# The next layer's value and output matrices joined within the feed-forward, a shorter FP4 rounding, and one wait on a transfer dropped

### What is the reference?

```python
def attn_layer(x, Wqkv, qs, ksc, Wo):           # DIM 128, HEADS 16, DIM_HEAD 64, WINDOW 32
    qkv = x @ Wqkv
    q, k, v = jnp.split(qkv, 3, -1)
    ...
    out = local_attention(q, k, v)
    out = out.transpose(0, 2, 1, 3).reshape(b, n, INNER)
    return out @ Wo
...
def ffn_layer(x, g, bln, W1, b1, W2, b2):       # 128 -> 2 * 341 -> 128
    ...
    hg = xn @ W1 + b1
    a, gate = jnp.split(hg, 2, -1)
    return a * jax.nn.gelu(gate, approximate=False) @ W2 + b2
for i in range(DEPTH):                          # DEPTH 6
    x = attn_layer(shift_tokens(x), Wqkv[i], q_scale[i], k_scale[i], Wo[i]) + x
    x = ffn_layer(shift_tokens(x), ln_g[i], ln_b[i], W1[i], b1[i], W2[i], b2[i]) + x
...
_GRID = jnp.array([0.0, 0.5, 1.0, 1.5, 2.0, 3.0, 4.0, 6.0], dtype=jnp.float32)
_MID = jnp.array([0.25, 0.75, 1.25, 1.75, 2.5, 3.5, 5.0], dtype=jnp.float32)
def fp4_quant_dequant(x):                       # blocks of 16 along the last axis
    scale = jnp.max(jnp.abs(xb), axis=-1, keepdims=True) / 6.0
    scale = jnp.maximum(scale, jnp.float32(1e-12))
    xn = xb / scale
    idx = jnp.searchsorted(_MID, jnp.abs(xn))
    q = _GRID[idx] * jnp.sign(xn) * scale
```

### What does the change do?

The joining block is kept for the first layer alone, ahead of the loop. For the next layer, the feed-forward transposes W_v in two pieces of four (after sequences 1 and 2) and multiplies it with W_o in four pieces of four heads (after sequences 3 to 6); each piece goes through the bank `psT` and is copied out by DVE, and the next transposition of tokens into `psT` waits for that copy. The products with `scl` that build `tab` move behind the feed-forward's loop on GpSimd. The last sequence's `shift_tokens` before the feed-forward no longer waits for its transfers; the reader of that data has a wait of its own. In the FP4 rounding, the comparisons with 0.25, 0.75, 1.25 and 1.75 give way to two roundings by adding and subtracting a large constant, and a minimum; the same is done in the helper `fp4` for the three weight matrices.

```diff
@@ -876,8 +876,9 @@
             sp.dma_start(dst[:, :, 0:64], src[:, b, 1:5, 0:64]).then_inc(n, 16)
             sp.dma_start(dst[1:P, :, 64:128], src[0:P - 1, b, 1:5, 64:128]).then_inc(n, 16)
             sp.dma_start(dst[0:1, :, 64:128], src[P - 1:P, b, 0:4, 64:128]).then_inc(n, 16)
-            sp.wait_ge(n, so_far)
-            sp.sem_inc(S["passed"], 1)
+            if so_far is not None:
+                sp.wait_ge(n, so_far)
+                sp.sem_inc(S["passed"], 1)
 
         def load_feed_forward(sp, l):
             n = S["f_loaded"]
@@ -902,38 +903,34 @@
                 for b in range(2):
                     shift_tokens(sp, xs[:, b], XF, b, "xs_loaded", 48 * b + 48)
 
+        with nc.Block() as block:
+            @block.tensor
+            def _(pe):
+                for j in range(8):
+                    m = nc.tensor.transpose(psQ[:, j * P:(j + 1) * P], wv[:, j * P:(j + 1) * P], ident[:])
+                m.then_inc(S["wv_turned"], 2)
+                pe.wait_ge(S["wvT_ready"], 2)
+                for h in range(LH):
+                    r = slice(64 * (h % 2), 64 * (h % 2) + 64)
+                    tgt = (psK if h % 2 else psU)[:, (h // 2) * P:(h // 2 + 1) * P]
+                    m = nc.tensor.matmul(tgt, wvT[r, h // 2, :], wo[r, h // 2, :], start=True, stop=True)
+                m.then_inc(S["uw_summed"], 4)
+
+            @block.vector
+            def _(v):
+                v.wait_ge(S["wv_turned"], 2)
+                nc.vector.tensor_copy(PT[:, 1, :], psQ[:]).then_inc(S["wvT_ready"], 2)
+                v.wait_ge(S["uw_summed"], 4)
+                uv = uw[:].rearrange("p (a two) g c -> p two a g c", two=2)
+                nc.vector.tensor_copy(uv[:, 0], psU[:].rearrange("p (g a c) -> p a g c", g=4, a=2))
+                nc.vector.tensor_copy(uv[:, 1], psK[:].rearrange("p (g a c) -> p a g c", g=4, a=2)).then_inc(S["uw_ready"], 4)
+
+            @block.gpsimd
+            def _(g):
+                for k in range(4):
+                    nc.gpsimd.tensor_tensor(tab[:, k], trig[:, k], bcast(scl[:, k // 2, :], 1, 4), ALU.mult).then_inc(S["scl_tab"], 1)
+
         with nc.Fori(0, LAYERS) as l:
-            with nc.Block() as block:
-
-                @block.tensor
-                def _(pe):
-                    for j in range(8):
-                        m = nc.tensor.transpose(psQ[:, j * P:(j + 1) * P], wv[:, j * P:(j + 1) * P], ident[:])
-                    m.then_inc(S["wv_turned"], 1)
-                    pe.wait_ge(S["wvT_ready"], l + 1)
-                    for h in range(LH):
-                        r = slice(64 * (h % 2), 64 * (h % 2) + 64)
-                        tgt = (psK if h % 2 else psU)[:, (h // 2) * P:(h // 2 + 1) * P]
-                        m = nc.tensor.matmul(tgt, wvT[r, h // 2, :], wo[r, h // 2, :], start=True, stop=True)
-                    m.then_inc(S["uw_summed"], 1)
-
-                @block.vector
-                def _(v):
-                    v.wait_ge(S["wv_turned"], l + 1)
-                    nc.vector.tensor_copy(PT[:, 1, :], psQ[:]).then_inc(S["wvT_ready"], 1)
-                    v.wait_ge(S["uw_summed"], l + 1)
-                    uv = uw[:].rearrange("p (a two) g c -> p two a g c", two=2)
-                    nc.vector.tensor_copy(uv[:, 0], psU[:].rearrange("p (g a c) -> p a g c", g=4, a=2))
-                    nc.vector.tensor_copy(uv[:, 1], psK[:].rearrange("p (g a c) -> p a g c", g=4, a=2)).then_inc(S["uw_ready"], 1)
-
-                @block.gpsimd
-                def _(g):
-                    for k in range(4):
-                        nc.gpsimd.tensor_tensor(tab[:, k], trig[:, k], bcast(scl[:, k // 2, :], 1, 4), ALU.mult).then_inc(S["scl_tab"], 1)
-
-
-
-
             count = lambda b, j: l * 32 + b * 4 + (j + 2)
             seq = lambda b: l * B + b + 1
             moved = lambda b, j, n: (b + (j + n) // 4, (j + n) % 4)
@@ -949,7 +946,7 @@
 
                     def before_feed_forward(b):
                         sp.wait_ge(S["x_added"], count(b, 3) + 1)
-                        shift_tokens(sp, xsA[:, b], XA, b, "xa_loaded", shifted(b))
+                        shift_tokens(sp, xsA[:, b], XA, b, "xa_loaded", shifted(b) if b + 1 < B else None)
 
                     before_attention(2, 0)
                     for b in range(4):
@@ -1296,13 +1293,39 @@
                                 m = nc.tensor.matmul(o, Hh[0:114, b % 2, k, j * P:(j + 1) * P], w2[0:114, k, :], start=(k == 0), stop=(k == 2))
                         m.then_inc(S["f_out"], 1)
 
+                    def turn_values(b, n):
+                        if n == 0:
+                            pe.wait_ge(S["w_loaded"], l * (16 * 5) + 16 * 10)
+                        pe.wait_ge(S["f_xnT"], seq(b + 1) + 1)
+                        for k in range(4):
+                            m = nc.tensor.transpose(psT[:, k * P:(k + 1) * P], wv[:, (4 * n + k) * P:(4 * n + k + 1) * P], ident[:])
+                        m.then_inc(S["wv_turned"], 1)
+
+                    def join_values(b, n):
+                        two, part = n // 2, n % 2
+                        r = slice(64 * two, 64 * two + 64)
+                        pe.wait_ge(S["wvT_ready"], l * 2 + 4)
+                        pe.wait_ge(S["f_xnT"], seq(b + 1) + 1)
+                        for k in range(4):
+                            hp = 4 * part + k
+                            m = nc.tensor.matmul(psT[:, k * P:(k + 1) * P], wvT[r, hp, :], wo[r, hp, :], start=True, stop=True)
+                        m.then_inc(S["uw_summed"], 1)
+
                     turn_x(seq(0))
                     for b in range(B):
                         up(b)
                         if b + 1 < B:
+                            if b in (2, 3):
+                                pe.wait_ge(S["wvT_ready"], l * 2 + b + 1)
+                            if b >= 4:
+                                pe.wait_ge(S["uw_ready"], l * 4 + b + 1)
                             turn_x(seq(b + 1))
                         if b > 0:
                             down(b - 1)
+                        if b in (1, 2):
+                            turn_values(b, b - 1)
+                        if b in (3, 4, 5, 6):
+                            join_values(b, b - 3)
                     down(B - 1)
 
                 @block.scalar
@@ -1361,6 +1384,16 @@
                             m = nc.vector.scalar_tensor_tensor(out=Hh[0:FC[k], b % 2, k, :], in0=banks[k][0:FC[k], :], scalar=b1[0:FC[k], k:k + 1], in1=G[0:FC[k], k, :], op0=ALU.add, op1=ALU.mult)
                         m.then_inc(S["f_h"], 1)
 
+                    def keep_turned(n):
+                        v.wait_ge(S["wv_turned"], l * 2 + n + 3)
+                        nc.vector.tensor_copy(PT[:, 1, 512 * n:512 * n + 512], psT[:]).then_inc(S["wvT_ready"], 1)
+
+                    def keep_joined(n):
+                        two, part = n // 2, n % 2
+                        uv = uw[:].rearrange("p (a two) g c -> p two a g c", two=2)
+                        v.wait_ge(S["uw_summed"], l * 4 + n + 5)
+                        nc.vector.tensor_copy(uv[:, two, :, 2 * part:2 * part + 2, :], psT[:].rearrange("p (g a c) -> p a g c", g=2, a=2)).then_inc(S["uw_ready"], 1)
+
                     normalise(0)
                     for b in range(B):
                         if b + 1 < B:
@@ -1368,6 +1401,10 @@
                         gated(b)
                         if b > 0:
                             add(b - 1)
+                        if b in (1, 2):
+                            keep_turned(b - 1)
+                        if b in (3, 4, 5, 6):
+                            keep_joined(b - 3)
                     add(B - 1)
 
                 @block.gpsimd
@@ -1376,6 +1413,9 @@
                         g.wait_ge(S["f_xn"], seq(b))
                         g.wait_ge(S["f_rstd0"], seq(b) + 1)
                         nc.gpsimd.tensor_tensor(rs[:], ve[:], mhalf[:, 0:4], ALU.pow).then_inc(S["f_rstd"], 1)
+                    g.wait_ge(S["w_loaded"], l * (16 * 5) + 16 * 10)
+                    for k in range(4):
+                        nc.gpsimd.tensor_tensor(tab[:, k], trig[:, k], bcast(scl[:, k // 2, :], 1, 4), ALU.mult).then_inc(S["scl_tab"], 1)
         with nc.Block() as block:
             @block.sync
             def _(sp):
@@ -2414,10 +2454,14 @@
 QSTEPS = 12
 DOWN = ((0, 128), (128, 128), (256, 96))
 
+HALVES = 1.5 * 2 ** 22
+ODD_HALVES = HALVES + 0.5
+
+
 def fp4(nc, v, step, src, out, t, signs_of, signs_ready):
...
@@ -2427,13 +2471,12 @@
     signs_of()
     step(nc.vector.scalar_tensor_tensor(out=ab, in0=xn, scalar=-1.0, in1=xn, op0=ALU.mult, op1=ALU.max))
     nc.vector.tensor_scalar(hi, ab, 5.0, 2.0, ALU.is_gt, ALU.mult)
-    step(nc.vector.tensor_scalar(lo, ab, 0.25, None, ALU.is_gt))
+    nc.vector.tensor_scalar(lo, ab, HALVES, HALVES, ALU.add, ALU.subtract)
+    step(nc.vector.tensor_scalar(odd, ab, ODD_HALVES, ODD_HALVES, ALU.add, ALU.subtract))
```

(33 more changed lines are left out.)

### Where does the old version spend its time?

The page is one execution under the profiler, slowest core; times in us unless marked ns, Lnnn a source line. Parts: engine busy times, 40 slices in busy tenths (PEclk is TensorE's granted clock), DMA queues, the critical chain, the costliest instruction groups (busy, mean ns, idle before and its releaser), DMA issues. The chain is left out here.

```text
span 6056.3 us, 158309 instructions
## 1 busy us (share of the span) xinstructions
PE 4845.4 (80%) x66736; PEld 2886.7 (48%) x66736; DVE 4297.9 (71%) x6416; ACT 2312.6 (38%) x3178; POOL 3100.3 (51%) x1867
## 2 busy tenths in 40 slices
PE   4899689988998899889988998899846956852567
PEld 2556445544554455445544554455434644531345
DVE  4455389967996799679967997799742655525995
ACT  1344345534553455345534553455310422211232
POOL 4730067736773677357745774577433225773111
PEclk8899899999999999999999999999965977765665
DMA  3000000000000000000000000000034211233000
GB/s 113 1 4 2 24 13 9 9 23 13 9 9 23 12 10 9 23 12 10 9 23 10 11 9 23 10 12 9 24 116 184 53 50 54 86 77 57 1 1 15
DMA packets 225346, 175.62 MB, mean 29 GB/s; under 512 B 128012, under 2 KB 196638, under 8 KB 223006
## 3 DMA queue, kind: packets, MB, share of 16 engines
q1 hardware_dynamic: 198526, 127.81, 7.3%
q0 software_dynamic: 25856, 34.30, 2.2%
q10 hardware_dynamic: 288, 3.34, 0.1%
HBM read 103.01 MB, written 50.96 MB: 25 GB/s over the span
## 5 line engine op out<-in xcount | busy, mean ns | idle before, releaser
L1234 POOL TENSOR_TENSOR Lrn<-Lss,Lmhalf 128x16 f32<-128x16 f32 x384 | 1119.3, 2915 | 530.6 <-DVE Lss L1150 530.6
L990 PE MATMUL LpsT<-Luw,LxsT 128*32 128x512 f32 x6144 | 824.0, 607 | 57.6 <-issue 33.8
L1240 POOL TENSOR_TENSOR Lra<-Lra,Lrn 128x1024 f32<-128x1024 f32 x384 | 730.5, 1902 | 45.5 <-POOL Lrn L1234 30.4
L1081 ACT ACTIVATE LU<-LpsT 128x512 f32<-128x512 f32 x768 | 456.8, 595 | 539.8 <-PE LpsT L990 539.7
L1146 DVE TENSOR_REDUCE Lss<-Lsq 128x16 f32<-128x1024 f32 x384 | 466.5, 1215 | 153.1 <-ACT Lsq L1077 150.6
L1252 POOL TENSOR_TENSOR Lpr<-Lpr,Lrden 128x1024 f32<-128x1024 f32 x192 | 365.2, 1902 | 285.4 <-DVE Lrden L1212 285.4
L1168 DVE TENSOR_TENSOR Lra<-Lra,Lrb 128x1024 f32<-128x1024 f32 x384 | 468.9, 1221 | 6.6
L978 PE MATMUL LpsK<-Lwqk,LxsT 128*128 128x512 f32 x768 | 396.6, 640 | 45.9 <-ACT LkT L1098 32.8
L1011 PE MATMUL LpsU<-LkT,LqT 64*32 64x64 f32 x24576 | 425.2, 219 | 0.0
L978 PE MATMUL LpsQ<-Lwqk,LxsT 128*128 128x512 f32 x768 | 390.3, 632 | 37.3 <-ACT LqT L1086 15.5
L1011 PEld LDWEIGHTS LpsU<-LkT,LqT 64*32 64x32 f32 x24576 | 383.9, 109 | 63.2 <-issue 46.7
(11 more groups left out here) (589 smaller groups left out, 10069.8 us busy)
## 6 DMA issues: line engine op xcount, KB each, us to landing
Rtoep<-Kernels SPq DMA_DIRECT2D x32, 1024.0 KB
Lwqk<-L_ffn_Wqkv SPq DMA_DIRECT2D x7, 1024.0 KB, 5.0
Lxs<-XF SPq DMA_DIRECT2D x50, 128.0 KB
Lxs<-XF SPq DMA_DIRECT2D x50, 127.0 KB
LxsA<-LXA SPq DMA_DIRECT2D x48, 128.0 KB
LxsA<-LXA SPq DMA_DIRECT2D x48, 127.0 KB
BySlot<-L_ffn_c_empty SPq DMA_DIRECT2D x1, 5152.0 KB, 32.6
Cxb<-BySlot SPq DMA_DIRECT2D x16, 322.0 KB, 3.1
```

Of the source, the lines that this page charges most:

```text
L990: m = nc.tensor.matmul(psT[32 * q:32 * q + 32, :], xsT[:, par, j, 32 * n:32 * n + 32], uw[:, q, :, :], start=True, stop=True, tile_positio ...
L1081: nc.scalar.activation(U[:, j, n, :], psT[:], ACT.Copy).then_inc(S["u_copied"], 1)
L1234: nc.gpsimd.tensor_tensor(rn[:, 16 * s:16 * s + 16], ss[:, 16 * s:16 * s + 16], mhalf[:, 16 * s:16 * s + 16], ALU.pow).then_inc(S["rn_read ...
L1240: nc.gpsimd.tensor_tensor(A, A, bcast(rn[:, 16 * s:16 * s + 16], 2, LD), ALU.mult).then_inc(S[nrm], 1)
```

### What were the times without the change?

| what | value |
|---|---|
| time, median of 3 runs | 6063.95 us (6062.76 to 6066.74) |
| the profiled execution, its own time | 6058.17 us |
| its span | 6056.3 us |
| PE busy | 4845.4 us, 80% |
| DVE busy | 4297.9 us, 71% |
| steady feed-forward of the second layer, 1305.80 to 1363.70 | PE 57.67, DVE 33.38, ACT 17.59, POOL 6.04 us busy of 57.90, granted clock 1.00 |
| the four transpositions of a sequence's tokens there | 0.60 us |
| around the joining block, 1368.20 to 1382.50 | PE 5.73, DVE 3.60, POOL 2.76 us busy of 14.30, granted clock 0.64 |
| memory and FP4 loop, 5650 to 5975 | DVE 296.46, PE 209.89, ACT 126.19, POOL 43.06 us busy of 325, granted clock 0.68 |

### Did it help?

Faster: a run takes 0.74% less time than it did.

| | time |
|---|---|
| before, median of 4 runs | 6064.99 us (6062.76 to 6066.74) |
| changed, median of 4 runs | 6020.69 us (6012.01 to 6026.37) |
| ratio, 95% interval | 0.9926 [0.9909, 0.9943] |

The change takes 44 us off; 52 us were forecast.

The account below looks back on a forecast made before the run. PE was taken to fill the steady feed-forward (57.67 of 57.90 us) and DVE to bound the FP4 loop (296 of 325 us). 17 + 9 + 24 + 2.5 = 52 us off 6064 gave 6012 us, range 5990 to 6036.

Parts of the forecast that it names:

- The work that moved: In the feed-forward: four joins and two turns add 5.0 us to PE, 5.5 us with small stalls; six times, 33 us.
- the shorter FP4 rounding: Memory and FP4 loop, bound by DVE: 28 us less DVE time, some 24 us reaching the end; weights' three quantisations 2.5 us.
- the discount: Memory and FP4 loop: of 28 us DVE time saved, some 24 us reach the end, as the memory's chain begins to show.
- The turns of the loop: At five of six layer ends, the joining block's 10.0 us with nothing beside it go: 50 us.
- The 4.4 us: At the layer loop's turn, between last addition and first PE work: barrier and jump back, expected to stay.
- A joining piece of four products: In the feed-forward: a join of four costs 0.95 us, from twelve down matmuls taking 2.84 us, 0.24 each.
- A turning piece: In the feed-forward: a turn of four transpositions costs 0.60 us on PE.
- the joining: Moved from the layer ends into the feed-forward: 50 us won, 33 us given back, net gain 17 us.
- The dropped wait: Between attention and feed-forward: of 2.45 us behind the issue about 1.5 us go, six times: 9 us; the 6.55 us issue remains.
- The rival of the forecast: Feed-forward: six pieces per layer, sharing one PSUM bank, each cost 2 us extra: 72 us, 6084 us; slower given 0.03.

### Why was the prediction right, and which terms were off?

The forecast was 6012 us, 52 us off; the measured time is 6020.7 us, 44 us off, inside the range of 5990 to 6036. Not every term held. The work that moved into the feed-forward cost 10 us more than forecast, the attention took 11 us more in the trace where nothing was forecast, and the rounding gave 3 us more in its trace (29.5 for 26.5). That the total is only 8 us short owes something to luck: the two profiled executions are 35 us apart, the medians 44.

**The main cause is the shorter FP4 rounding.** The forecast gave it 24 us in the memory and FP4 loop and 2.5 us in the weights. With the rounding alone changed the kernel took 6028.3 us against 6061.3, 33 us off. In that trace the loop is 27.9 us shorter (326.6 to 298.7 us) for 27.6 us less work on DVE (297.15 to 269.56 us), and the weights give 1.6 us. The price by durations was right: one instruction of 885 ns gone and one turned into 521 ns, 1.25 us for each of 16 units, 1.0 us for each of 8. What was off is the discount: the forecast let 24 of 28 us through, as the recurrent memory's chain of steps would begin to show, and all of it came through (in the changed kernel's own trace 26.2 of 27.6 us). DVE was busy 91% of that loop. Little of the chain came up. The changed kernel's longest waits of DVE in the loop (waited for, us in total, times, longest):

```profile
DVE Mc_n L3153 <- ACT Mc_sqr L3015: 8.9, 8, 3.8
DVE Mc_hhm L3202 <- PE Mc_psC L2929: 5.9, 4, 3.5
```

The first was 8.9 us in the kernel before too; the second was 3.5 us there, once, so 2.4 us came up. The Trainium skill, in "VectorE: DVE Perf Modes" (the perf-mode tier table), gives fp32 `tensor_scalar` in SBUF twice the rate of an operation with two tensors. The trace agrees in the direction: it is faster, if not twice as fast, 520 ns against 885 to 892 for the same 704 elements (1.7 times); the sum goes by these durations.

**The turns of the loop gave what was forecast.** 50 us were expected at five layer ends, the 10.0 us of the joining block on its own at each; the traces have 72.2 us before and 22.7 after, 49.5 less. The 4.4 us that the forecast put down to the barrier and the jump back stayed, as expected: 4.3 to 4.7 us at each turn. They are now all that is left there.

**The work that moved cost more than forecast, and this step missed.** The two transposing and four joining pieces were given 33 us, 5.5 us in each of six feed-forwards; they cost 42.7 us, 7.1 us each. Three terms were off:

- A joining piece of four products. It was priced at 0.95 us, by the down products' 2.84 us for twelve, and the sequence grows by 1.27 us, from 8.27 to 9.54. The products themselves cost what the down products do: their records in the trace, two for each product, start 0.112 us apart in both, 0.90 us for the eight of the piece. The other 0.37 us lie at its two ends, 0.19 us where PE goes over from the down products (114 rows) to these (64 rows) and 0.18 us where it goes on to the up products (128 rows). It is so in all 24 pieces. The piece of transpositions (128 rows) has no such ends. The copy has no part in it: in the second layer the next up product starts at 1343.64, and the copy runs from 1343.75 to 1344.44. That the change of the number of rows causes the two ends is likely, but no run varies it alone.
- A turning piece was over-priced: its 0.60 us are the time to the end of its last record, and the next product starts 0.44 us after the piece's first, so the sequence grows from 8.27 to 8.71 us only. Two of 0.44 and four of 1.27 are 6.0 us.
- One was not priced at all: GpSimd's products for `tab` fell beside the last sequence's normalisation, whose instructions took up to 770 ns instead of 343, and PE waited. With those products held back until the last gate was done, the feed-forwards were 6.8 us shorter in sum, 1.1 us each, and no instance took more than 348 ns.

6.0 and 1.1 us are the 7.1. By the Trainium skill, "SBUF — State Buffer" (who interferes with whom), a DVE operation that reads one tensor through two ports contends with GpSimd for a pair of ports that one of them holds for its whole instruction. The trace agrees that the two collide, and that the slow one here was DVE: the four GpSimd products took 2.77 us beside it and 2.76 us in the kernel before, with DVE idle.

So the joining nearly cancels: with it alone the kernel took 6054.3 us against 6061.3, 7 us off where 17 were forecast.

**The dropped wait gave what was forecast.** 9 us were expected; the stretches shrank by 9.8 us, from 10.5 to 8.9 us each, and with that part alone the kernel took 6050.0 us against 6061.3. The 6.5 us for which the third transfer of each shift holds the SyncE queue remained, as the forecast said.

**The attention was taken as unchanged, and this step missed too.** Its six stretches sum to 3051.2 us instead of 3040.4. Over eight traces, one execution each, they are 3037 to 3041 us in the four whose kernels have not both the joining inside and the dropped wait, and 3044 to 3051 us in the four whose kernels have. PE, DVE, ACT and GpSimd have the same instructions there. A layer's attention is longer where more of it was granted 1.2 GHz: 511.6 us with 29.4 us at that level, 505.6 with 16.7. What brings more time at that level is open; 33 us for the rounding alone and 13 us for the joining and the dropped wait together make 46 us, close to the whole change's 44 to 45.

The rival of the forecast, six pieces per layer that each throw the engines out of step by 2 us beyond their own time (6084 us), did not happen: the copies of 0.69 us ran beside the up products, and a sequence grew by 0.44 or 1.27 us in all, piece included, and by 2.37 us where the `tab` products fell.

### What carries over to other kernels?

A block that is removed from a loop gives its whole idle stretch, but its work must be priced again at the place where it goes: here 50 us were won at the turns and 43 us given back in a stage where PE had 0.2 us of 57.9 free. Price it by how much later the next work starts and not by the piece's own duration: four joining products of 1.16 us cost 1.27, four transpositions of 0.60 us cost 0.44. Where one engine is busy 91% of a stage, work taken off that engine can come back one for one (here 27.6 us of work, 27.9 us of time), and the dull term, one instruction less per unit, was worth more than the rearrangement of a layer. When work moves to an idle engine, look at what the busy engines do at that moment: beside four small GpSimd products, four DVE instructions on PE's path took twice their time.

### What did the runs show that was not expected?

- The third transfer of `shift_tokens`, one partition row in four runs of 64 numbers, holds the SyncE queue for 6.45 to 6.60 us in all 98 instances before, where the transfers of 128 and 127 rows ahead of it hold it for 0.65 to 0.88 us. All 98 come right behind the transfer of 127 rows, and packets of 256 bytes run all through them: 386 to 396 from 0.7 us into the issue to its end, about 15 ns apart, and the last of them starts 1.5 to 1.6 us after that end. So the transfer ahead may be what holds the issue, and not the transfer of one row itself; no run has them in another order. One of these issues lies on the path ahead of every layer's feed-forward: with the wait gone, 8.9 us remain between the two stages, 6.5 of them this issue.
- The attention of one layer, with equal instructions, varies from 504.5 to 511.6 us between layers and traces, and goes with the time granted at 1.2 GHz (16.5 to 29.4 us). In a kernel of which it is half, this scatter (the four runs of the changed kernel span 14 us) is as large as the 13 us that the joining and the dropped wait gained together.
